# Two aggregations as matmuls of 64 rows and 64 columns, one batch each, into two banks

### Which function is being tuned?

```python
h = jnp.maximum(_layernorm(x, axis=-1), 0.0)
x = x + _L0_gnn_ref(h, adj, ...)     # first part
h = jnp.maximum(_layernorm(x, axis=-1), 0.0)
x = x + _L1_gnn_ref(h, adj, ...)     # second part
...
# _L0_gnn_ref
agg = jnp.einsum('nm,bmd->bnd', A_hat, features)
x = agg.reshape(-1, d)
h = jax.nn.relu(_batchnorm(x @ W1.T + b1, g1, be1))
out = _batchnorm(h @ W2.T + b2, g2, be2)
# _L1_gnn_ref
h = jax.nn.relu(jnp.einsum('ts,bsh->bth', adj, x @ Wg0 + bg0))
h = jax.nn.relu(jnp.einsum('ts,bsh->bth', adj, h @ Wg1 + bg1))
# then LSTM passes over windows of 1 to 4 tokens
```

### Which lines change?

A new helper `per_batch` issues two matmuls for each tile: one reads partitions 0 to 63 (first batch) and writes 64 columns of one bank, the other reads partitions 64 to 127 and writes 64 columns of the next bank. Each takes the 64 x 64 block of the matrix as moving operand. The weights of each are 64 rows by 128 columns. The copy to SBUF, `evacuate_batches`, reads both banks and puts the halves of each tile side by side again. Other users of PSUM move to make room: the first part's hidden matmuls go from banks 2 to 5 to banks 4 to 7, and the transposes of the second part's pipeline (`back("l0c", ...)`) have one bank instead of two.

```diff
@@ scalar engine
+            def evacuate_batches(g, par, bank, dst, ready, used, done, uses=1):
+
+                act.wait_ge(ready, g + 1)
+                past(act, used, uses * (g - 1))
+                nc.scalar.copy(dst.rearrange("p (i b t) -> p b i t", b=2, t=T),
+                               PS[:, bank:bank + 2, 0:GT * T].rearrange("p b (i t) -> p b i t", t=T)).then_inc(done, 1)
+
             def l0_hidden(g, par):
                 act.wait_ge(s("l0_w"), g + 1)
                 for m in range(HALVES):
-                    last = nc.scalar.activation(Y1[:, m, bass.ds(g * GC, GC)], PS[:, 2 + 2 * m + par, :], ACT.Identity,
+                    last = nc.scalar.activation(Y1[:, m, bass.ds(g * GC, GC)], PS[:, 4 + 2 * m + par, :], ACT.Identity,
...
-                (1, lambda g, par: evacuate(g, par, par, st[:, 2, par, :], s("l0_agg"), s("l0_w"), s("l0_e"))),
+                (1, lambda g, par: evacuate_batches(g, par, 2 * par, st[:, 2, par, :], s("l0_agg"), s("l0_w"), s("l0_e"))),
...
-                (3, lambda g, par: evacuate(g, par, 2, st[:, 2, par, :], s("l1_agg"), s("l1_w0"), s("l1_e"))),
+                (3, lambda g, par: evacuate_batches(g, par, 1, st[:, 2, par, :], s("l1_agg"), s("l1_w0"), s("l1_e"))),
@@ vector engine
-                (0, residual("l0c", 0)),
+                (0, residual("l0c", 0, 1)),
@@ tensor engine
+            def per_batch(bank, data, blocks):
+
+                for i in range(GT):
+                    for b in range(2):
+                        q = slice(b * T, (b + 1) * T)
+                        last = mm(PS[:, bank + b, i * T:(i + 1) * T], tile(data[q], i), blocks[q, q], start=i == 0,
+                                  stop=i == GT - 1, skip_group_check=True)
+                return last
...
-                per_token_tile(par, st[:, 1, par, :], AhatT[:]).then_inc(s("l0_agg"), 1)
+                per_batch(2 * par, st[:, 1, par, :], AhatT).then_inc(s("l0_agg"), 1)
...
-                    last = mm(PS[:, 2 + 2 * m + par, :], mats[:, M_W1A + m, :], st[:, 2, par, :], start=True, stop=True)
+                    last = mm(PS[:, 4 + 2 * m + par, :], mats[:, M_W1A + m, :], st[:, 2, par, :], start=True, stop=True)
...
-                per_token_tile(2, st[:, 1, par, :], AT[:]).then_inc(s("l1_agg"), 1)
+                per_batch(1, st[:, 1, par, :], AT).then_inc(s("l1_agg"), 1)
...
-            each_group([(5, l1_w1), (0, back("l0c", st[:, 0], 2)), (3, l1_w0), (6, l1_agg2), (2, l1_agg)])
+            each_group([(5, l1_w1), (0, back("l0c", st[:, 0], 1)), (3, l1_w0), (6, l1_agg2), (2, l1_agg)])
```

### What did one profiled run look like?

One profiled execution on the slowest core, in us unless ns is written; L12 is line 12 of the kernel. 1 busy time (PEld: TensorE's weight loads), 2 busy tenths in 40 slices (PEclk: granted clock), 3 DMA queues, 4 the chain that ended last, 5 costly groups with the idle time before them and its releaser, 6 DMA issues.

```text
span 598.9 us, 9677 instructions
## 1 busy us (share of the span) xinstructions
PE 546.8 (91%) x2984; PEld 436.6 (73%) x2984; DVE 461.9 (77%) x1249; ACT 444.8 (74%) x922; POOL 167.6 (28%) x307
## 2 busy tenths in 40 slices
PE   2999597699999999999999999999989999999974
PEld 2545232488887788888988888867777888888863
DVE  4775677589966999988977778887568989898774
ACT  3999485599968888878767666575758787878763
POOL 4553000343390000000000001131356566564320
PEclk9999799599999999999999999999999999999997
DMA  7300000030000000000000000000000000000001
GB/s 236 122 2 1 0 1 1 0 109 34 2 1 0 1 2 1 1 0 2 1 1 1 1 1 0 2 1 2 0 1 7 31 36 20 36 20 36 20 35 53
DMA packets 5697, 12.22 MB, mean 20 GB/s; under 512 B 1040, under 2 KB 1296, under 8 KB 5520
## 3 DMA queue, kind: packets, MB, share of 16 engines
q1 hardware_dynamic: 4752, 10.49, 4.9%
q10 hardware_dynamic: 896, 1.14, 0.7%
HBM read 7.43 MB, written 4.19 MB: 19 GB/s over the span
## 4 chain that ended last, share of the span: by engine, by line
PE 52%; DVE 6%; ACT 5%; issue 2%; POOL 1%; DVEq 0%; ACTq 0%; POOLq 0%
PE PS L987 19%; PE PS L996 10%; PE PS L802 9%; PE PS L809 4%; PE PS L938 2%; PE PS L962 2%; PE PS L921 2%; PE PS L905 2%; PE PS L948 1%; ACT gates L524 1%; ACT early L321 1%; DVE cell L765 1%; DVE ig L763 1%; DVE gates L781 1%; POOL norm L348 1%
## 5 line engine op out<-in xcount | busy, mean ns | idle before, releaser
L524 ACT ACTIVATE gates<-PS,gate_bias 128x512 f32<-128x512 f32 (+1 forms) x230 | 145.0, 672 | 32.2 <-PE PS L996 22.7
L987 PE MATMUL PS<-h_hi,w 128*128 128x512 f32 (+1 forms) x460 | 145.8, 385 | 3.3 <-DVE h_lo L684 1.4
L987 PEld LDWEIGHTS PS<-h_hi,w 128*128 128x128 f32 x460 | 86.4, 188 | 21.2 <-issue 3.1
L987 PE MATMUL PS<-h_lo,w 128*128 128x512 f32 (+1 forms) x230 | 88.1, 383 | 0.0
L996 PE MATMUL PS<-s_hi,w 128*128 128x512 f32 (+1 forms) x256 | 82.1, 382 | 1.1 <-DVE s_lo L785 1.0
L392 POOL TENSOR_TENSOR early<-h_hi,h_lo 128x512 f32<-128x512 f32 x16 | 21.4, 1341 | 193.2 <-DVE h_lo L785 193.2
L348 POOL TENSOR_TENSOR norm<-var_eps,half_neg 128x4 f32<-128x4 f32 x64 | 66.8, 1044 | 21.0 <-ACT st L321 13.6
L329 DVE BATCH_NORM_STATS2 tstats<-X 128x6 f32<-128x128 f32 x256 | 55.5, 279 | 7.2 <-DMA X<-in_x 5.1
L321 ACT ACTIVATE st<-X,norm 128x128 f32<-128x128 f32 x128 | 53.4, 509 | 9.2 <-POOL norm L352 9.2
L781 DVE TENSOR_TENSOR gates<-gates 128x512 f32<-128x512 f32 (+1 forms) x66 | 44.3, 671 | 16.0 <-ACT gates L538 15.6
L996 PEld LDWEIGHTS PS<-s_hi,w 128*128 128x128 f32 x256 | 48.0, 188 | 9.6 <-DVE s_lo L785 2.0
(11 more groups left out here) (121 smaller groups left out, 1094.2 us busy)
## 6 DMA issues: line engine op xcount, KB each, us to landing
X<-in_x SPq DMA_DIRECT2D x16, 256.0 KB, 3.9
out<-X SPq DMA_DIRECT2D x16, 256.0 KB, 2.0
raw_w<-in_lstm SPq DMA_DIRECT2D x1, 2048.0 KB, 7.9
mats<-in_mats ACTq DMA_DIRECT2D x1, 768.0 KB, 8.9
rows<-in_rows ACTq DMA_DIRECT2D x1, 192.0 KB, 6.7
mats<-in_mats ACTq DMA_DIRECT2D x1, 64.0 KB, 3.4
A<-in_adj ACTq DMA_DIRECT2D x2, 16.0 KB, 3.7
AT<-in_adjt ACTq DMA_DIRECT2D x2, 16.0 KB, 3.7
```

The costliest lines, as they stand in the source:

```text
L524: nc.scalar.activation(gates[:, n % 2, gate, 0:width(p)], bank(gate, n, p), func, bias=gate_bias[:, col:col + 1]).then_inc(s(name + "_done ...
L987: last = mm(bank(gate, n, p), wt[:, p - 1, gate, :], windows((h_hi, h_lo)[part], p, j, half, u), start=k == 0, stop=k == 2 and j == 0)
```

### What were the times without the change?

| | us |
|---|---|
| median of 3 runs | 601.99 |
| lowest, highest | 601.15, 602.81 |
| the profiled execution's own time | 601.46 |
| its span in the trace | 598.9 |
| TensorE matmul busy | 546.8 (91%) |
| VectorE busy | 461.9 (77%) |
| ScalarE busy | 444.8 (74%) |
| GpSimd busy | 167.6 (28%) |

### What did the forecast say?

The prediction took ScalarE to bound the first part and TensorE the second, with ScalarE close behind. An added 0.11 us for each of 16 groups, 1.8 us, on the 602.0 us before gave 603.8 us, range 599.0 to 611.0.

### Faster or slower?

The edit cost 1.3% of the run time.

| | before | changed |
|---|---|---|
| median us | 602.0 (4 runs) | 609.78 (4 runs) |
| lowest, highest | 601.15, 602.81 | 608.32, 612.1 |
| span of the profiled execution | 598.9 | 608.3 |

The ratio is 1.0133, 95% interval 1.0105 to 1.0161: 1.3% slower, 7.8 us. By the ratio this is slower by more than 0.3%.

A forecast was written before the change was run, and what follows sets the result against it.

The forecast's parts named there:

- TensorE bounds the second part, ScalarE close behind: Second part, 120 to 150 us: TensorE busy 29.59 of 30.00 us, ScalarE 28.86; a period is 3.98 us, ScalarE needs about 3.83.
- The weight loads don't halve, so the new pieces cost more than half of the old ones: Aggregation: 16 pieces still load 128 columns of weights each, so it takes an estimated 1.0 us instead of 0.89.
- rival of pieces that don't shrink: Second part: each aggregation takes 0.89 us more, 14 us in all; given little weight.
- 0.11 us a turn for slower pieces and two interruptions: Second part: aggregation 1.0 us instead of 0.89, full-height loads interrupted twice a period; 0.11 us times 16 groups, 1.8 us.
- The first part absorbs its share: First part, 30 to 60 us: ScalarE is the limit, TensorE has spare time, so a slower aggregation should not move the end.
- The single bank of the transposes costs nothing: Second part: L656 ends at 143.04, the next transposes come a period after 141.54, so one bank adds nothing.
- The strongest way to the other side: Batches' pieces run side by side, aggregation towards 0.45 us; ScalarE stops the gain at 2.4 us, giving 599.6; no separate chance.

### Why was the prediction right in direction and short in size?

The main cause of the 7.8 us is that in the second part TensorE goes from full-height matmuls (128 rows) to half-height ones (64 rows) and back once a turn, that is, once in each pass through the stages of its pipeline. A turn takes 4.32 us instead of 3.98, 0.34 more; over the 12 turns in which both aggregations run it makes 3.9 us in the profiled executions, as the last three of them are shorter and grew by 0.30. With the second part alone changed the kernel took 606.72 us, 4.8 us over the 601.96 of the kernel before. With the aggregations interleaved, so that a turn has one more such pair of changes and the same matmuls, the turn grew by another 0.38 us and the time to 613.85 us. The second cause is the first part's start: by the lengths of its matmuls TensorE came to its upper speed at 24 us instead of 15 in the profiled execution, and at about 20 us in two profiled executions of other kernels with the same first part.

The steps of the prediction (603.8 us, range 599.0 to 611.0), point by point:

- **TensorE bounds the second part, ScalarE close behind: right.** A turn grew by all that TensorE's work grew, and TensorE was busy 30.00 of 30.00 us from 150 to 180, ScalarE 25.88.
- **The weight loads don't halve, so the new pieces cost more than half of the old ones: the size about right, the reason wrong.** A piece is one recorded matmul. The 16 new ones of an aggregation take 1.04 us, the forecast had 1.0. But their loads did halve: 52 ns from load to load, against 111 ns a piece before, and 16 times 52 ns is less than the 0.89 us of before. This takes both the half height and the alternation between the two halves of the rows. With the same matmuls in the order first batch, then second batch, the loads came every 85 ns and the kernel took 620.11 us; with all 128 rows and 64 columns a piece took 108 ns and the kernel 627.26 us. The last is what the forecast's rival of pieces that don't shrink describes, at 0.89 us an aggregation and 14 us in all: the aggregation grew by 0.84 us, but the time by 25 us, since the first part didn't absorb its share either (a turn of 3.51 us against 3.17). The Trainium skill, page "TensorE: Matmul & The Clock Gate", section "The mechanism", says that loads are pulled ahead of running matmuls when their row groups don't conflict; the 52 ns with the halves alternating and the 85 ns without agree in direction.
- **0.11 us a turn for slower pieces and two interruptions: the step that failed in size.** The forecast put slower pieces and the changes of height at 0.11 us together; they cost 0.34 us. They don't lie in the new pieces alone: these took 1.04 us for an aggregation instead of 0.89, near the forecast's 1.0, but the full-height matmuls ahead of them and behind them, which the forecast left as they were, took 0.99 us instead of 0.89 each. At both borders the next load no longer starts 0.11 us ahead of its matmul. The forecast took its cost for all 16 groups; 12 turns paid 3.9 us, and the first turns, where one aggregation runs, 0.5 us more. So its sum for the second part should be 4.4 us and not 1.8. By the Trainium skill, page "TensorEngine Tiling (Array Packing)", section "Key Properties", a change of the tiling mode drains TensorE; the traces fit that, with 0.34 us a turn for going there and back, and 0.38 for the further pair.
- **The first part absorbs its share: right in the steady stretch, wrong at the start.** A steady turn of the first part is 3.17 us before and 3.16 after, set by ScalarE. But the forecast read only this stretch. At the start TensorE works without a gap at its lower speed, and with the new pieces the speed stayed low for longer: 512-column matmuls took their short times from 15 us on before, from about 24 us on after. With the first part alone changed the kernel took 603.8 us, 1.8 us over the kernel before. With the first four of 16 groups put back to the old form the kernel took 606.49 us, 3.3 us under the 609.78 of the changed kernel.
- **The single bank of the transposes costs nothing: right.** In the first turns the third transposes wait 0.9 us for the residual, but from the first transposes to the first aggregation it is 6.79 us before (105.41 to 112.20) and after (110.13 to 116.92).
- **The strongest way to the other side, pieces side by side that halve the aggregation to 0.45 us: half right.** With the halves alternating the loads do follow each other faster (52 ns apart, against 85 in the other order), and this keeps the changed kernel from the 620.11 us of the other order and the 627.26 us of the full-height form. But it brings twice as many pieces back to the old time and no further: 16 loads 52 ns apart make 0.83 us, against 0.89 before.

The two parts changed one at a time lose 1.8 and 4.8 us, 6.6 together, and the whole change 7.8. The changed kernel's runs lie 3.8 us apart (608.32 to 612.1), and in its profiled execution the first part ended 4.2 us late, against 2.3 us with the first part alone changed. A difference of this size between executions would cover the missing 1.2 us; for the medians that isn't shown. Also open is why the speed rises later. It hangs on the first four groups, and what in their new form does it (the columns, the number of pieces, the copy) is not shown. Half height isn't needed for it: with all 128 rows and 64 columns four 512-column pieces still took 3.14 us at 18.43 us.

### What carries over to other kernels?

- Before splitting a matmul by rows in a stage that TensorE bounds, count how often a turn goes between full and half height. Here each pair of changes cost 0.34 to 0.38 us, and a part of it in the untouched matmuls next to the new ones. A stage in which all matmuls have the same half height wasn't tried.
- With 128 stationary columns in fp32, 64 moving columns instead of 128 brought nothing by themselves here (108 ns a piece against 111). Half height brought the loads to 85 ns apart and the alternation of the two row halves to 52, so keep that order.
- Read the start of a stage by itself: slack in the steady turns says nothing of the first microseconds, where TensorE may still run at the lower speed.

### What did the runs show of the hardware?

- A full-height fp32 piece with 128 stationary columns takes 108 ns with 64 moving columns and 111 ns with 128.
- Half-height loads came every 52 ns with the row halves alternating and every 85 ns in two blocks.
- Between two full-height groups the next load starts 0.11 us ahead of its matmul. At a change of height, in either direction, the two start together, and a turn with two such changes is 0.34 us longer.
- At the start of the changed kernel TensorE stayed at its lower speed while it was busy without a gap: from 11.37 us on there is none in its timeline up to 24 us, and it still ran its 512-column matmuls at the times of the lower speed, 3.51 us for four pieces at 20.59 us against 1.98 at 25.06. With 128 x 128 pieces in the first groups it came to the short times at 15 us.
